# Self-attention's transfers and VectorE order set anew, later keys held back, expert weights spread in three groups

**Profiler page.** One profiled execution on the slowest core, in us unless ns is written; L12 is line 12 of the kernel. 1 busy time (PEld: TensorE's weight loads), 2 busy tenths in 40 slices (PEclk: granted clock), 3 DMA queues, 4 the chain that ended last, 5 costly groups with the idle time before them and its releaser, 6 DMA issues.

```text
span 959.3 us, 15465 instructions
## 1 busy us (share of the span) xinstructions
PE 860.8 (90%) x5897; PEld 199.1 (21%) x5897; DVE 791.0 (82%) x1038; ACT 816.3 (85%) x905; POOL 87.6 (9%) x150
## 2 busy tenths in 40 slices
PE   6867877999999999999989998999999999989986
PEld 3511211211111111111112211111111111113432
DVE  6868578689989898989986499999989998965846
ACT  4667676999999999999999999999999999992312
POOL 4602033000000000000000000000000000000000
PEclk9978787999999999999999999999999999999999
DMA  7844055642314132232211122322213231304040
GB/s 252 113 105 147 6 125 176 194 109 72 104 48 116 53 89 67 76 93 67 87 39 42 50 73 62 99 69 73 85 58 95 65 96 47 117 2 126 1 121 22
DMA packets 29056, 82.58 MB, mean 86 GB/s; under 512 B 10524, under 2 KB 14956, under 8 KB 27008
## 3 DMA queue, kind: packets, MB, share of 16 engines
q0 software_dynamic: 10688, 45.19, 16.8%
q1 hardware_dynamic: 17186, 32.90, 12.6%
q10 hardware_dynamic: 1104, 3.45, 1.0%
HBM read 68.36 MB, written 11.38 MB: 83 GB/s over the span
## 4 chain that ended last, share of the span: by engine, by line
PE 41%; ACT 26%; issue 10%; DVE 9%; DMA 7%; SPq 3%; POOL 2%; ACTq 1%; DVEq 0%; POOLq 0%
ACT ring L341 25%; PE ps L313 18%; PE ps L284 15%; PE ps L1165 3%; DMA region_q<-sscr_self 2%; PE ps L1179 2%; DMA kscr_cross<-region_k 2%; DMA region_k<-kscr_cross 2%; DVE lane L357 2%; SPq L417 1%; SPq L416 1%; DVE region_q L348 1%; SPq L932 1%; PE ps L434 1%; POOL region_q L550 1%
## 5 line engine op out<-in xcount | busy, mean ns | idle before, releaser
L341 ACT ACTIVATE ring<-ps 128x1024 f32<-128x1024 f32 (+1 forms) x836 | 770.4, 1050 | 47.9 <-PE ps L284 46.9
L313 PE MATMUL ps<-ring,vx_cross 128*9 128x512 f32 x3024 | 396.8, 597 | 1.9 <-DVE oev L378 1.4
L284 PE MATMUL ps<-region_q,region_k 52*128 52x512 bf16 x1632 | 291.9, 387 | 43.2 <-ACT ring L341 14.7
L284 PEld LDWEIGHTS ps<-region_q,region_k 52*128 52x128 bf16 x1632 | 69.4, 93 | 462.2 <-ACT ring L341 410.4
L357 DVE SCALAR_TENSOR_TENSOR lane<-lane,region_q 128x1024 f32<-128x1024 f32 x120 | 147.0, 1225 | 4.1
L348 DVE TENSOR_SCALAR region_q<-ps 128x1024 int32<-128x1024 f32 x60 | 73.3, 1222 | 31.4 <-PE ps L284 31.2
L357 DVE SCALAR_TENSOR_TENSOR bound_queries<-bound_queries,region_q 128x1024 f32<-128x1024 f32 x60 | 73.5, 1225 | 2.1
L1262 ACT ACTIVATE ring<-ps 128x512 f32<-128x512 f32 (+1 forms) x28 | 16.5, 596 | 60.2 <-PE ps L1165 60.2
L313 PEld LDWEIGHTS ps<-ring,vx_cross 128*9 128x9 f32 x3024 | 45.1, 88 | 108.0 <-issue 81.5
L313 PE MATMUL ps<-ring,vx_self 128*9 128x512 f32 (+3 forms) x384 | 45.0, 561 | 12.4 <-DVE ring L368 6.0
L1165 PE MATMUL ps<-xT,region_m 128*128 128x512 f32 (+1 forms) x112 | 53.2, 600 | 1.7 <-issue 1.7
(11 more groups left out here) (202 smaller groups left out, 530.6 us busy)
## 6 DMA issues: line engine op xcount, KB each, us to landing
kst_self<-in_mask POOLq DMA_DIRECT2D x32, 400.5 KB, 4.1
yn<-in_mask POOLq DMA_DIRECT2D x24, 400.5 KB, 6.5
region_k<-kscr_cross SPq DMA_DIRECT2D x30, 306.0 KB
region_k<-kscr_cross SPq DMA_DIRECT2D x30, 204.0 KB
kscr_cross<-region_k POOLq DMA_DIRECT2D x24, 204.0 KB, 3.4
kTscr<-region_m POOLq DMA_DIRECT2D x8, 408.0 KB, 4.5
region_m<-in_mask POOLq DMA_DIRECT2D x1, 3202.0 KB, 18.4
yn<-in_mask POOLq DMA_DIRECT2D x8, 398.5 KB, 6.3
```

What stands on the lines that cost most here:

```text
L284: last = pe.matmul(ps[:, 2 * (k % SLOTS) + a, at:at + m], key_stack(n, step.unit, step.pair, rows, kt), qs[rows, step.pair, q0:q0 + m], st ...
L313: ins = pe.matmul(ps[row:row + VW, pl.banks[step.unit], q0 - step.x * BANK:BANK], held, weights, start=kt == 0 if pl.causal else k == firs ...
L341: act.activation(out, banks, ACT.Exp).then_inc(sem(n + "_exped"), 1)
```

**Starting point.**

| What | Before |
|---|---|
| median of 3 runs | 961.87 us (961.07 to 963.53) |
| profiled execution: time | 961.14 us |
| its span in the trace | 959.3 us |
| TensorE busy | 860.8 us (90%) |
| VectorE busy | 791.0 us (82%) |
| ScalarE busy | 816.3 us (85%) |
| GpSimd busy | 87.6 us (9%) |
| granted TensorE clock, mean | 0.97 |

**Computes.**

```python
# 16 heads of 8; x is 1024 x 128, the context 6404 x 128
attn = softmax(q @ k.T / sqrt(8) + causal, axis=-1)
x = layernorm(x + (attn @ v) @ wo + bo)
attn = softmax(q2 @ k2.T / sqrt(8) + mask * -1e9, axis=-1)
x = layernorm(x + (attn @ v2) @ wo2 + bo2)
w = scatter(softmax(top_k(x @ Wg, 2)))
h = silu(x @ W1[e]) * (x @ W2[e])
y = sum_e w[:, e] * (h @ W3[e]) + (silu(x @ Ws1) * (x @ Ws2)) @ Ws3
out = layernorm(x + y)
```

**Modification.**

- Self-attention's queries are loaded first for the first half of the columns (both waves of pairs), then for the second half. The mask column is loaded ahead of them.
- A unit's store takes five DMAs in self-attention and six in cross-attention in place of eight: the sums of the weights go two or four rows at a time.
- The key pieces are stored with a semaphore for each of two buffers and without a wait between them; the copy of the keys for the general path is one DMA, after the late keys. Unit 0 starts with 25 tiles of keys and not 31, and unit 1's keys are loaded only when the late keys of unit 0 have landed.
- VectorE's pieces between self-attention's units come in another order. The work for the second half's queries moves from unit 0 to unit 2. Shared steps: unit 0 at other places, unit 2 two instead of four. The comparisons of the mask's rows start in unit 3, not 1.
- Expert weights are spread in groups of 3, 4 and 4 chunks, each with its semaphore; the first half's first group is spread inside attention. `region_k` and `region_q` change places for them.
- The last unit's second store moves from ScalarE's queue to GpSimd's, and the table for Silu is loaded behind the branch.

```diff
 EVENLY = (3, 16, 28, 41)
-SHARED_AT = {0: (5, 44), 1: (6, 18, 30, 42), 7: (2, 13, 24, 35), 8: (5, 49), 9: (9, 20, 31, 42), 15: (2, 13, 24, 35)}
-FIRST_TILES = 31
+SHARED_AT = {0: (12, 24), 1: (2, 13, 24, 35), 2: (34, 46), 3: (6, 18, 29, 41), 7: (2, 13, 24, 35), 8: (5, 49), 9: (9, 20, 31, 42),
+             15: (2, 13, 24, 35)}
+FIRST_TILES = 25
+STORES = {"self": 5, "cross": 6}
...
-                dve.wait_ge(sem(f"{n}_stored{u % 2}"), 128 * (u // 2))
+                dve.wait_ge(sem(f"{n}_stored{u % 2}"), 16 * STORES[n] * (u // 2))
...
-                dve.wait_ge(sem(f"self_stored{u % 2}"), 128 * 4)
+                dve.wait_ge(sem(f"self_stored{u % 2}"), 16 * STORES["self"] * 4)
...
-        def store_quadrants(eng, pl, u, c):
+        def store_quadrants(eng, pl, u, c, done=None):
...
             n, x = pl.name, pl.halves[u]
-            cols = slice(x * BANK, (x + 1) * BANK)
+            cols, done = slice(x * BANK, (x + 1) * BANK), done or sem(f"{n}_stored{u % 2}")
+            head = 4 * (u % 4) + 2 * c if n == "self" else 2 * (u % PAIRS)
+            weights = lambda quadrants: bass.AP(oev, (32 * 2 * c + HD) * 2 * BANK + u % 2 * BANK, [[32 * 2 * BANK, quadrants], [1, BANK]])
+            if n == "cross":
+                eng.dma_start(dens[32 * c + head:32 * c + head + 2, cols], weights(2)).then_inc(done, 16)
+            elif c == 0:
+                eng.dma_start(dens[head:head + 4, cols], weights(4)).then_inc(done, 16)
             for a in range(2):
-                row = 32 * (2 * c + a)
-                if n == "self":
-                    head = 2 * (2 * (u % 4) + c) + a
-                    sums, weight = xT[head * HD:(head + 1) * HD, cols], dens[head:head + 1, cols]
-                else:
-                    head = 2 * (u % PAIRS) + a
-                    sums = other[head * HD:(head + 1) * HD, :] if c else xT[head * HD:(head + 1) * HD, cols]
-                    weight = dens[32 * c + head:32 * c + head + 1, cols]
-                eng.dma_start(weight, oev[row + HD:row + VW, u % 2, :]).then_inc(sem(f"{n}_stored{u % 2}"), 16)
-                eng.dma_start(sums, oev[row:row + HD, u % 2, :]).then_inc(sem(f"{n}_stored{u % 2}"), 16)
+                row, at = 32 * (2 * c + a), (head + a) * HD
+                sums = other[at:at + HD, :] if n == "cross" and c else xT[at:at + HD, cols]
+                eng.dma_start(sums, oev[row:row + HD, u % 2, :]).then_inc(done, 16)
...
-                load_queries(sp, "self", lo, hi, slice(0, T), sem(f"self_q_loaded{wave}"))
+                load_queries(sp, "self", lo, hi, half(0), sem(f"self_q_loaded{wave}"))
+            load_queries(sp, "self", 0, PAIRS, half(1), sem("self_q_loaded2"))
...
         def spread_pe(pe, n, x):
             for i in range(2):
-                pe.wait_ge(sem(f"{n}_stored{i}"), 128 * (2 if n == "self" else 4) * (x + 1))
+                last = 3 if n == "cross" and x and i else 0
+                pe.wait_ge(sem(f"{n}_stored{i}"), 16 * (STORES[n] * (2 if n == "self" else 4) * (x + 1) - last))
+            if last:
+                pe.wait_ge(sem("cross_last"), 16 * last)
             pe.matmul(ps[:, AUX, :], hsel[:, :], dens[:, half(x)], start=True, stop=True).then_inc(sem(n + "_spread"), 1)
         def reciprocal_dve(dve, ch, n, x, i):
...
         w3 = region_m[:, 2 * HID:2 * HID + len(FCH) * D].rearrange("p (j c) -> p j c", c=D)
-        wbc = [region_q[:, i * T:(i + 1) * T] for i in range(6)] + [region_k[:, i * T:(i + 1) * T] for i in range(5)]
-        SPREADS = 6
+        wbc = [region_k[:, i * T:(i + 1) * T] for i in range(3)] + [region_q[:, i * T:(i + 1) * T] for i in range(6)] + \
+            [region_k[:, i * T:(i + 1) * T] for i in range(3, 5)]
+        SPREADS = ((0, 1, 2), (3, 4, 5, 6), (7, 8, 9, 10))
...
         weighed = lambda i: sum(j < NEXP for j, _ in UNITS[:i + 1])
+
+        def spread_weights(sp, j, x, done):
+
+            c, m = FCH[j]
+            r = 0
+            while r < m:
+                e = (c + r) // HE
+                k = min(m - r, (e + 1) * HE - c - r)
+                sp.dma_start(wbc[j][r:r + k, half(x)], bass.AP(wscr, e * T + x * BANK, [[0, k], [1, BANK]])).then_inc(done, 16)
+                r += k
...
-            store_unit(sp, SELF, 2)
+            for u in (2, 3):
+                store_unit(sp, SELF, u)
...
-            for u in (3, 4, 5):
+            for u in (4, 5):
...
-            sp.wait_ge(sem("k_stored"), 8 * 48)
+            sp.wait_ge(sem("cross_k_late"), 16 * NTERM)
...
-            queries_sp_cross(sp, 1)
...
-                else:
+                if u == 2:
+                    queries_sp_cross(sp, 1)
+                if u == PAIRS:
...
+            for j in SPREADS[0]:
+                spread_weights(sp, j, 0, sem("w_spread0"))
...
-                for i in range(2):
-                    sp.wait_ge(sem(f"cross_stored{i}"), 128 * PAIRS)
+                sp.wait_ge(sem("cross_stored0"), 16 * STORES["cross"] * PAIRS)
+                sp.wait_ge(sem("cross_stored1"), 16 * (STORES["cross"] * PAIRS - 3))
+                sp.wait_ge(sem("cross_last"), 16 * 3)
+                sp.wait_ge(sem("w_spread0"), 16 * sum(map(segments, SPREADS[0])))
...
                     sp.wait_ge(sem("cross_wT"), 2)
                     sp.dma_start(wscr[:, half(1)], wT[:, half(1)]).then_inc(sem("w_stored1"), 16)
                     sp.wait_ge(sem("w_stored1"), 16)
-                for j, (c, m) in enumerate(FCH[:NEXP]):
-                    r = 0
-                    while r < m:
-                        e = (c + r) // HE
-                        k = min(m - r, (e + 1) * HE - c - r)
-                        sp.dma_start(wbc[j][r:r + k, half(x)], bass.AP(wscr, e * T + x * BANK, [[0, k], [1, BANK]]))\
-                            .then_inc(sem("w_spread_late") if x else sem(f"w_spread{j // SPREADS}"), 16)
-                        r += k
+                for i, js in enumerate(SPREADS):
+                    if x or i:
+                        for j in js:
+                            spread_weights(sp, j, x, sem(f"w_spread{3 * x + i}"))
             for x in range(HALVES):
                 sp.wait_ge(sem("ffn_normed"), (x + 1) * QT // HALVES)
                 sp.dma_start(out[0, half(x), :].rearrange("(t p) c -> p t c", p=P), yn[:, tiles(x).start:tiles(x).stop, :])\
...
+            ld(mk[:, :], A["mask"][0, :].rearrange("(p j) -> p j", p=P), "ld_mk")
...
-            ld(mk[:, :], A["mask"][0, :].rearrange("(p j) -> p j", p=P), "ld_late")
...
                 pool.wait_ge(sem("k_split"), p + 1)
-                if p >= 1:
-                    pool.wait_ge(sem("k_stored"), 48 * p)
...
                     pool.dma_start(bass.AP(kscr["cross"], p * PIECE + part * HD * LP, [[3 * HD * LP, H], [LP, HD], [1, PIECE]]),
-                                   kp[:, at:at + PIECE]).then_inc(sem("k_stored"), 16)
-                piece = slice(p * PIECE, (p + 1) * PIECE)
-                pool.dma_start(kTscr[:, piece], kT_cross[:, piece]).then_inc(sem("kT_saved"), 16)
+                                   kp[:, at:at + PIECE]).then_inc(sem(f"k_stored{p % 2}"), 16)
                 if (p + 1) * PIECE >= FIRST_TILES * P > p * PIECE:
-                    pool.wait_ge(sem("k_stored"), 48 * (p + 1))
+                    for b in range(2):
+                        pool.wait_ge(sem(f"k_stored{b}"), 48 * ((p + 2 - b) // 2))
                     load_keys(pool, 0, 0, FIRST_TILES * P, "cross_k_first")
-            pool.wait_ge(sem("k_stored"), 48 * PAIRS)
+            for b in range(2):
+                pool.wait_ge(sem(f"k_stored{b}"), 48 * PAIRS // 2)
             load_keys(pool, 0, FIRST_TILES * P, LP, "cross_k_late")
+            pool.wait_ge(sem("cross_k_late"), 16 * NTERM)
+            pool.dma_start(kTscr[:, :], kT_cross[:, :]).then_inc(sem("kT_saved"), 16)
             pool.wait_ge(sem("extrema"), 2 * PAIRS)
-            pool.wait_ge(sem("kT_saved"), 16 * PAIRS)
-            pool.wait_ge(sem("cross_k_late"), 16 * NTERM)
+            pool.wait_ge(sem("kT_saved"), 16)
...
+            pool.wait_ge(sem("cross_evicted"), HALVES * PAIRS)
+            store_quadrants(pool, CROSS, HALVES * PAIRS - 1, 1, sem("cross_last"))
...
                     pe.wait_ge(sem("self_q_loaded1"), 16 * QLOADS)
+                if k == SELF.start[4]:
+                    pe.wait_ge(sem("self_q_loaded2"), 16 * QLOADS)
...
             def first_half(k):
                 k -= SELF.start[4]
                 if k == 8:
-                    pe.wait_ge(sem("ld_late"), 16 * 10)
+                    pe.wait_ge(sem("ld_late"), 16 * 9)
                     pe.wait_ge(sem("self_evicted"), 4)
                     value_bias_pe(pe)
-                if k == 16:
+                if k == 14:
                     pe.wait_ge(sem("v_bias"), 2)
                     spread_pe(pe, "self", 0)
-                if k == 23:
+                if k == 20:
                     project_out(pe, "self", 0, w["o1"], xT, AUX, 0)
                 if k == 30:
```

(119 more changed lines are left out.)

**Outcome.** The edit saved 1.2% of the run time.

| What | Before | Changed |
|---|---|---|
| median | 961.49 us (4 runs) | 950.35 us (4 runs, 948.94 to 951.43) |
| ratio to before, 95% interval | | 0.9879 (0.9858 to 0.9900) |
| profiled execution: time | 961.14 us | 949.6 us |
| its span | 959.3 us | 947.8 us |
| ScalarE starts cross-attention | 148.00 us | 125.77 us |

A forecast was written before the change was run, and what follows sets the result against it. ScalarE's exponentials were taken to set the pace from about 180 us to attention's end, with gains in front and behind. About 18 us in front, net 14: 961.9 - 14 + 1.8 - 5.5, about 944 us, range 936 to 954.

The forecast's parts named there:

- 6 to 8 us, forecast from loading only half of self-attention's queries first: Before self-attention: ScalarE's 8.12 us wait ends with a 22.23 us query load; cutting it to 512 columns saves 6 to 8 us.
- Most of a wait of 5.22 us: Behind SyncE's stores of self-attention's sums: five transfers a unit, not eight, remove most of ScalarE's 5.22 us wait.
- All of a third wait of 5.56 us: At cross-attention's first keys: four pieces, not five, stored without waiting on each other, remove ScalarE's whole 5.56 us wait.
- 1 to 3 us from the order of VectorE's work: In front of the stage paced by ScalarE: reordered VectorE work may give 1 to 3 us more.
- A new stall of 3 to 5 us: At tile 25, which now needs what tile 31 needed: ScalarE stalls some 3 to 5 us for the late key load.
- 1.8 us for two steps moved from VectorE to ScalarE: In attention, bound by ScalarE: moving two steps from VectorE to ScalarE costs 1.8 us.
- 5.5 us behind attention: Behind attention: 4.5 us from three weight groups, 0.5 us from moved stores, up to 1 us from TensorE not pausing; 5.5 us.
- The strongest way to the other side: Units 0 and 2: VectorE reaches shared steps too late, ScalarE stalls 25 us, about 967 us; slower had chance 0.06.

**Why the prediction was right, and which term of it was off.**

The main cause of the outcome: the kernel became 11.1 us faster, because ScalarE reaches cross-attention 22.2 us earlier (125.77 us against 148.00 us) and the feed-forward layer is 6.6 us shorter; it did not become 27 us faster, because the same change makes a new stall of 15.57 us between cross-attention's units 0 and 1 (51 tiles of keys each), where unit 1's keys take 38.4 us to land beside GpSimd's copy of all keys (3264 KB) and its load of the mask's first row (3202 KB). With those two transfers moved behind unit 1's keys, these landed in 21.7 us, the stall was gone, and the kernel took 934.1 us, 15.9 us less than the changed one.

I forecast 944 us, within 936 to 954, and faster with a chance of 0.89; measured were 950.35 us. The direction and the range held, the likeliest value was 6.4 us too low. That the miss is no larger is in part luck: the new stall cost 11.6 us more than the 4 us I gave it, while the time gained in front of cross-attention was 22.2 us for about 18, and the time gained behind attention 6.6 us for 5.5.

- *6 to 8 us, forecast from loading only half of self-attention's queries first.* The load takes 13.19 us in the chain of waits, not 22.23 us, and ScalarE's wait for it fell from 8.12 to 1.28 us. With the full load put back the kernel took 957.5 us, 7.5 us more than the changed one: right in cause and size.
- *Most of a wait of 5.22 us, forecast from five transfers for eight in storing a unit's sums.* It is 0.98 us in the changed kernel. With eight transfers put back it was there again (5.31 us) and the kernel took 954.17 us, 4.2 us more: right.
- *All of a third wait of 5.56 us, put down to cross-attention's first keys.* This was misread: 3.35 us of it are left in the changed kernel, although its keys are there. ScalarE's row named TensorE, and the reason behind TensorE stands in TensorE's own rows (the kernel before, 136 to 152 us):

```profile
142.83 0.83 PE L313 MATMUL ps<-ring,vx_self 128*9 128x384 f32 x8 [1.13 <-DVE ring L368]
145.63 0.86 PE L313 MATMUL ps<-ring,vx_self 128*9 128x256 f32 x16 [1.97 <-DVE ring L368]
147.28 1.46 PE L284 MATMUL ps<-region_q,region_k 52*128 52x512 bf16 x6 [0.80 <-DMA region_k<-kscr_cross]
```

  Already before the change TensorE waited 1.13 and 1.97 us for VectorE's causal masks and only 0.80 us for the keys; the masks' waits, of 0.78 and 0.92 us, are in the changed kernel too.
- *1 to 3 us from the order of VectorE's work.* This seems too small. At its 41st exponential, well inside the second half of self-attention's queries, ScalarE is 12.9 us ahead (92.55 us before, about 79.6 us after, the third of four in a row from 77.69 us on), and 22.2 us when cross-attention starts. The 9.3 us between are mostly the third wait's 2.2 us and many waits of 1 to 3 us that shrank. No run took the new order alone, so this share is read from the traces only and its cause is not shown.
- *A new stall of 3 to 5 us.* The term that was mis-sized, and put in the wrong place. I looked for it at tile 25, the first of unit 0's keys that are loaded late, and there ScalarE did not wait. The stall is at unit 1's first tile and 15.57 us long. I had seen that the late load no longer shares the DMA engines with unit 1's keys, but not that the held-back load meets the copy of the keys and the mask's row, both moved into exactly its time. With only the row moved behind unit 1's keys the stall was 4.63 us (939.68 us), with both it was gone (934.1 us). With unit 1's keys not held back instead, the late keys were late and ScalarE waited 11.23 us at tile 25 (945.42 us).
- *1.8 us for two steps moved from VectorE to ScalarE.* In agreement: in cross-attention ScalarE ran two exponentials more and was busy for 703.80 us, 1.83 us longer than before.
- *5.5 us behind attention.* It was 6.6 us, and nearly all of it is the second half's expert weights in three groups: 6.3 us of it come after VectorE's copy of these weights (50.6 us from there to the end before, 44.3 us after). That leaves 0.3 us for the stores taken from ScalarE's queue, which I had put at 0.5 us. With one common wait for the three groups put back, TensorE paused 4.75 us and then ran at a granted clock of 0.50 (1.2 GHz) from 924 to 929 us, and the kernel took 957.95 us, 7.7 us more than the changed one. Its profiled execution also began the feed-forward layer some 2 us slower; from the copy on it was 7.8 us longer.

The strongest way to the other side was that VectorE would reach the exponentials it takes over (the shared steps) too late and ScalarE stall 25 us. There is no such wait: ScalarE ran 43 steps on end through unit 0, and from 200 us to the end of attention it was idle for 7.9 us in all, against 6.0 us before.

Why the key load is so slow beside others, and not only then: by itself it took 21.7 us, with 0.12 to 0.25 of the 16 DMA engines at work (0.12 are two engines). The Trainium skill, in the page "DMA: Bandwidth & Descriptors", section "Why a DMA increments its semaphore by 16 and not by 1", says that a transfer is spread over the largest number of engines, up to 16, that divides the slowest dimension longer than 1 of both its sides. The key load's slowest dimension is the 3, 2 or 1 repeats of a part, and in the last case the 8 rows, so by that rule, as an estimate, its largest transfers (306 KB) run on three engines and the next (204 KB) on two. The shares of 0.14 and 0.12 at its end agree. The Trainium skill says on the same page, in "Queues, rings and completion order", that an engine takes packets in turn from the queues that have work for it. A bulk transfer on all 16 engines (their share was 0.92 to 1.02 while these two passed) would then slow the two or three that carry the keys, though the others have room; the 16.7 us lost over two bulk transfers fit this, but no run here shows the order of packets on one engine.

**What to carry to other kernels.**

When a transfer is held back, list everything that is released at the same event: here three transfers stood behind the same late keys, and the one that was needed next shared its few engines with two that were needed much later. Read a wait through: the engine named as releaser may itself have waited for a third. And give a load that feeds a run of matmuls its own semaphore for each part that is used at a different time; a pause of TensorE costs the pause and the matmuls at 1.2 GHz behind it.

**What the runs showed of the hardware that was not expected.**

- A key load of some 1.2 MB with nothing beside it took 21.7 us, at 52 to 82 GB/s. Beside two transfers of 3.2 MB it took 38.4 us, and from 176 to 184 us, near its end, 0.12 to 0.14 of the DMA engines were at work.
- At the passage from attention to the feed-forward layer, where the branch stands, TensorE pauses 1.69 to 2.24 us in all these kernels. In the changed kernel, with a pause of 2.04 us, the first twelve matmuls behind it took 5.39 us at a granted clock of 1.00. In the kernel that stores self-attention's units in eight transfers, with the same pause of 2.04 us, they took 7.08 us, and the clock was 0.63 from 866 to 869 us; in the kernel with one common wait for the weights they took 7.06 us (pause 2.14 us), in the kernel with both bulk transfers behind unit 1's keys 7.01 us (pause 2.24 us). In the four kernels with a pause of 1.69 or 1.70 us they took 5.39 us. Why the same pause lowers the clock in one execution and not in another stays open. It is 1.6 to 1.7 us, so differences of that size between two single traces should not be read as a cause.
